# A two-layer perceiver on eight cores: one block for the tail's stages, new load order, spiral convolution as a table of lags

### What does this kernel compute?

```python
x = x + L0_xattn(x, ctx)      # 16 heads of 64, rotary keys, clipped scores, softmax over 1024
x = x + L0_attn(norm(x))      # 16 heads of 16 over 64 tokens, gated
x = L0_ffn(x)                 # 8 experts, top 2, hidden 512, norms inside
x = x + L1_xattn(norm(x), ctx)# 16 heads of 16, softmax over 1024
h0 = norm(x); h = norm(h0) * w + b                       # L1_attn, the spiral stage
y = real(causal_convolution_over_batch(c**n, h) + last * c**(n+1)) * h
x = x + h0 + y + silu(norm(h0 + y) @ w1 + b1) @ w2 + b2
x = L1_ffn(x)                 # 8 experts, top 2, hidden 1024, and a shared expert
```

### Which lines change?

All five stages after `cross_attention_0` return their engine functions, and `program` runs them one after another in a single block, so that no barrier stands between them. Where a stage needs to wait for the one before, a semaphore does it: SyncE waits for `sa_done` before expert 7 and for `x1_done` before experts 5 to 7; the last VectorE operation of each stage is linked.

```diff
+            c.sa_done, c.x1_done = sem("sa_done"), sem("x1_done")
+            stages = []
             with ExitStack() as own:
-                self_attention_0(own, nc, A, sb, sem, c)
+                stages.append(self_attention_0(own, nc, A, sb, sem, c))
...
+            with nc.Block() as block:
+                @block.sync
+                def _(sp):
+                    for stage in stages:
+                        stage[0](sp)
```

```diff
+                if (part, i) == ("key", 2):
+                    dve.wait_ge(bo_loaded, 16)
+                    nc.vector.tensor_tensor(out=x[:], in0=x[:], in1=bo[:].unsqueeze(1).to_broadcast([P, TT, D]), op=ALU.add)
...
+                    if (u, t) == (UNITS - 2, 1):
+                        dve.wait_ge(x_added, TT - 1)
+                        tile_stats(nc, step, x, c.sa_work, slice(0, TT - 1))
...
+    lags = f["lags"]
+    step.link(nc.gpsimd.memset(lags[:], 0.0))
+    flat = lags[:].rearrange("p k b m -> p k (b m)")
+    for n in range(B):
+        first, many = n * (B + 1), B - n
+        step.link(nc.gpsimd.tensor_copy(flat[:, :, first:first + (B + 2) * (many - 1) + 1:B + 2], re[:, n, :].unsqueeze(2).to_broadcast([P, KT, many])))
+    step.link(nc.gpsimd.tensor_copy(lags[:, :, :, B], f["past"][:]))
```

```diff
             load_expert1(sp, A, c, 1)
-            load_columns(3)
-            load_columns(4)
-            for b in range(2, B):
-                load_rows(b)
...
+        for b in (3, 4, 5):
+            load_columns(b)
             sp.dma_start(c.spiral_w1, A["L1_attn_w1"].rearrange("(k p) n -> p k n", p=P)).then_inc(c.spiral_w_loaded, 16)
+        load_rows(2)
+        load_columns(6)
+        load_rows(3)
+        load_columns(7)
+        load_rows(4)
             sp.dma_start(c.spiral_w2, A["L1_attn_w2"].rearrange("(k p) n -> p k n", p=P)).then_inc(c.spiral_w_loaded, 16)
+        for b in (6, 5, 7):
+            load_rows(b)
+        for n in (2, 3, 4):
+            load_expert1(sp, A, c, n)
```

The query operations and products there are made in halves (batches 0 to 3, then 4 to 7); the copies of the second half are awaited only by `score(4)`. The bias products follow `score(0)`. Value products and head sums of batches 0 to 5 stand ahead of `weigh(7)`, those of 6 and 7 at the end:

```diff
+            if b == B - 1:
+                project_values(0, EARLY)
                 weigh(b)
...
+        project_values(EARLY, B)
```

```diff
+    def lag_terms(eng, k):
+        shape = [P, B, NOWN, B + 1]
+        rows = hT[:, k, R:P + NOWN].rearrange("p (m n) -> p n m", n=NOWN).unsqueeze(1).to_broadcast(shape)
+        return eng.tensor_tensor(out=terms[:, k], in0=rows, in1=lags[:, k].unsqueeze(2).to_broadcast(shape), op=ALU.mult)
...
+        step.link(lag_terms(nc.vector, 0))
+        nc.vector.tensor_reduce(out=y[:, 0], in_=terms[:, 0], axis=AX.X, op=ALU.add)
+        dve.wait_ge(late_terms, 1)
+        step.link(nc.vector.tensor_reduce(out=y[:, 1], in_=terms[:, 1], axis=AX.X, op=ALU.add))
```

More of the change, by code:

```diff
@@ L139, in program @@
                     with ExitStack() as own:
[L140 removed]
+                        stages.append(stage(own, nc, A, sb, sem, c))
             c.up["c"], c.down["c"] = (sb(n + "_c", [P, 3 * KT * H1], rest) for n in ("up", "down"))
@@ L179, in norm_stats, with tile_stats, tile_root @@
     work.norms += 1
+def tile_stats(nc, step, src, work, tiles):
+    for t in range(work.tiles)[tiles]:
+        last = nc.vector.bn_stats(work.stats[:, t, :], src[:, t, :])
+    step.link(last)
+    for t in range(work.tiles)[tiles]:
+        last = nc.vector.bn_aggr(work.mv[:, t, :], work.stats[:, t, :])
+    step.link(last)
+    nc.vector.tensor_scalar(work.var[:, tiles], work.mv[:, tiles, 1], EPS, None, ALU.add).then_inc(work.var_ready, 1)
+def tile_root(nc, pool, half, work, tiles, n):
+    pool.wait_ge(work.var_ready, n)
+    nc.gpsimd.tensor_tensor(out=work.rstd[:, tiles], in0=work.var[:, tiles], in1=half[:, tiles], op=ALU.pow).then_inc(work.rstd_ready, 1)
 def norm_apply(nc, dve, dst, src, work):
@@ L1105, in self_attention_0 @@
     outT = sb("sa_outT", [P, KT, 2, R], own)
-    work = NormWork(sb, sem, "sa", own, TT)
+    work = c.sa_work
     top = sb("sa_top", [P, B], own)
@@ new lines, in sync, with gpsimd @@
+    def sync(sp):
+        sp.dma_start(c.rows[:], A["rows"].to_broadcast([P, NROW])).then_inc(rows_loaded, 16)
+        sp.dma_start(c.e0_wgate[:], A["L0_ffn_gate_w"].rearrange("(k p) n -> p k n", p=P)).then_inc(c.e0_small_loaded, 16)
+        sp.dma_start(c.e0_b2[:], A["L0_ffn_b2"]).then_inc(c.e0_small_loaded, 16)
+        sp.dma_start(c.e0_b1[:], A["L0_ffn_b1"]).then_inc(c.e0_b1_loaded, 16)
+        for e in range(E - 1):
+            load_expert0(sp, A, c, e)
+    def gpsimd(pool):
+        tile_root(nc, pool, c.half, work, slice(TT - 1, TT), 2)
+        for s in c.finished:
+            pool.sem_clear(s)
+        step = Chain(pool, pool_step)
+        step.link(nc.gpsimd.memset(spread[:], 1.0))
+        for sign, base in ((1, 0), (-1, HD - 1)):
+            last = nc.gpsimd.affine_select(out=spread[:], in_=spread[:], compare_op=ALU.is_ge, fill=0.0,
+                                           base=base, pattern=[[sign, D]], channel_multiplier=-HD * sign)
+            step.link(last)
+        pool.sem_inc(spread_made, 1)
+        filter_powers(nc, step, c.spiral, c.cols)
@@ L1747, in _, with score @@
-            turn_mix(B - 1)
-            pe.wait_ge(mixT_ready, B)
+        def score(b):
+            pe.wait_ge(rawT_loaded[b % NCOLS], 16 * (b // NCOLS + 1))
+            if b >= 2:
+                pe.wait_ge(exp_done, b - 1)
+            if b == HB:
+                pe.wait_ge(late_qmix_ready, KT)
+            for k in range(KT):
+                for half in range(2):
+                    last = nc.tensor.matmul(score_ps[b % 2][:, half, :], qmix[:, k, b].rearrange("p g r -> p (g r)"),
+                                            rawT[b % NCOLS][:, k, half * 512:half * 512 + 512], start=k == 0, stop=k == KT - 1)
+            last.then_inc(score_mm, 1)
@@ L1753, in _ @@
                 last.then_inc(value_mm, 1)
-            for g in range(KT):
-                keep_clock(nc, ps[:, 7, :], ident, 3 + 2 * g)
-                pe.wait_ge(outT_ready, g + 1)
-                last = nc.tensor.matmul(proj_ps, outT[:, g].rearrange("p a r -> p (a r)"), wo[:, g, :], start=g == 0, stop=g == KT - 1)
-            last.then_inc(proj_mm, 1)
+        score(0)
+        bias_products()
+        score(1)
+        turn_probabilities(0)
+        for b in range(B):
+            if b + 2 < B:
+                score(b + 2)
+            if b + 1 < B:
+                turn_probabilities(b + 1)
+            if b == B - 1:
+                project_values(0, EARLY)
+            weigh(b)
+            if b > 0:
+                turn_mix(b - 1)
@@ L1762, in spiral_1 @@
+        turn_mix(B - 1)
+        project_values(EARLY, B)
+        for g in range(KT):
+            keep_clock(nc, ps[:, 7, :], ident, 3 + 2 * g)
+            pe.wait_ge(outT_ready, g + 1)
+            last = nc.tensor.matmul(proj_ps, outT[:, g].rearrange("p a r -> p (a r)"), wo[:, g, :], start=g == 0, stop=g == KT - 1)
+        last.then_inc(proj_mm, 1)
+    return sync, gpsimd, scalar, vector, tensor
 def spiral_1(own, nc, A, sb, sem, c):
-    ps, ident, re, past = c.ps, c.ident, c.spiral["re"], c.spiral["past"]
+    ps, ident = c.ps, c.ident
@@ new lines, in sync, with gpsimd @@
+    def sync(sp):
+        sp.wait_ge(c.x1_done, 1)
+        for e in range(5, E):
+            load_expert1(sp, A, c, e)
+    def gpsimd(pool):
+        pool.wait_ge(c.x1_done, 1)
+        nc.gpsimd.memset(hT[:, :, P:P + NOWN], 1.0).then_inc(ones_set, 1)
+        pool.wait_ge(vars_ready, 1)
+        nc.gpsimd.tensor_tensor(out=roots[:], in0=vars2[:], in1=c.half[:, 0:2], op=ALU.pow).then_inc(roots_ready, 1)
+        pool.wait_ge(ones_set, 1)
+        pool.wait_ge(hT_ready, KT)
+        lag_terms(nc.gpsimd, 1).then_inc(late_terms, 1)
+        norm_roots(nc, pool, work, c.half, 1)
```

1337 lines of the change are left out of this document (657 added, 680 removed).

### What does the profiler show before the change?

One profiled execution on the slowest core, in us unless ns is written; L12 is line 12 of the kernel. 1 busy time (PEld: TensorE's weight loads), 2 busy tenths in 40 slices (PEclk: granted clock), 3 DMA queues, 4 the chain that ended last, 5 costly groups with the idle time before them and its releaser, 6 DMA issues. The chain is left out here.

```text
span 779.0 us, 11969 instructions; the slowest of 8 cores (773.3 to 779.0 us)
## 1 busy us (share of the span) xinstructions
PE 736.9 (95%) x4314; PEld 583.3 (75%) x4314; DVE 548.1 (70%) x1086; ACT 411.2 (53%) x729; POOL 224.3 (29%) x236
## 2 busy tenths in 40 slices
PE   3999999999999999999999999999999899978897
PEld 1667888888888888888888888887675556657744
DVE  5589799799779879969989986675565433224333
ACT  3757667766656765856776675565222322210331
POOL 2553343443334334324334333331051100000000
PEclk9999999999999999999999999999999999999999
DMA  8500200200010020020001001000089986992910
GB/s 251 170 2 1 55 8 1 62 8 1 8 55 8 2 61 8 0 62 2 8 8 56 8 8 55 8 0 8 8 242 309 305 279 220 298 315 81 326 40 4
DMA packets 56202, 65.27 MB, mean 84 GB/s; under 512 B 14968, under 2 KB 48200, under 8 KB 56016
## 3 DMA queue, kind: packets, MB, share of 16 engines
q1 hardware_dynamic: 56144, 64.52, 27.3%
HBM read 64.38 MB, written 0.13 MB: 83 GB/s over the span
## 5 line engine op out<-in xcount | busy, mean ns | idle before, releaser
L458 POOL TENSOR_TENSOR keys<-kcos,ksin 128x512 f32<-128x512 f32 x128 | 167.6, 1310 | 299.3 <-DVE ksin L637 299.3
L536 ACT ACTIVATE p_hi<-clipped 128x512 fp32r<-128x512 f32 x128 | 81.1, 633 | 167.8 <-DVE clipped L646 167.8
L819 PEld LDWEIGHTS ps<-qblk,keys 128*128 128x128 f32 x1024 | 132.9, 191 | 15.6 <-POOL keys L458 2.5
L819 PE MATMUL ps<-qblk,keys 128*128 128x128 f32 x1024 | 136.1, 276 | 1.7 <-POOL keys L458 1.7
L646 DVE TENSOR_SCALAR clipped<-ps 128x512 f32<-128x512 f32 x128 | 87.6, 684 | 47.9 <-PE ps L819 47.0
L217 PE MATMUL ps<-zT_hi,wk_hi 128*128 128x512 f32 x256 | 112.4, 439 | 1.7 <-DVE kcos L635 1.7
L217 PE MATMUL ps<-p_hi,z_hi 128*128 128x512 f32 x256 | 103.0, 402 | 1.3 <-ACT mix L550 1.2
L218 PE MATMUL ps<-p_lo,z_hi 128*128 128x512 f32 x256 | 101.7, 397 | 0.0
L219 PE MATMUL ps<-p_hi,z_lo 128*128 128x512 f32 x256 | 101.6, 397 | 0.0
L219 PE MATMUL ps<-zT_hi,wk_lo 128*128 128x512 f32 x256 | 100.4, 392 | 0.0
L218 PE MATMUL ps<-zT_lo,wk_hi 128*128 128x512 f32 x256 | 100.2, 392 | 0.0
(11 more groups left out here) (330 smaller groups left out, 929.1 us busy)
## 6 DMA issues: line engine op xcount, KB each, us to landing
room<-in_ctx SPq DMA_DIRECT2D x11, 1024.0 KB, 7.3
x_rawT<-in_ctx_T SPq DMA_DIRECT2D x8, 1024.0 KB, 12.1
up_a<-in_L_ffn_w SPq DMA_DIRECT2D x8, 512.0 KB, 10.0
down_a<-in_L_ffn_w SPq DMA_DIRECT2D x8, 512.0 KB, 12.5
x_raw<-in_ctx SPq DMA_DIRECT2D x4, 1024.0 KB, 13.7
up_a<-in_L_ffn_W SPq DMA_DIRECT2D x3, 1024.0 KB, 11.9
down_a<-in_L_ffn_W SPq DMA_DIRECT2D x3, 1024.0 KB, 11.0
up_c<-in_L_ffn_W SPq DMA_DIRECT2D x3, 1024.0 KB, 15.0
```

The costliest lines, as they stand in the source:

```text
L458: nc.gpsimd.tensor_tensor(out=keys[u % 2][:, t % HALF, (t // HALF) * HS:(t // HALF + 1) * HS], in0=kcos[t % 2][:], in1=ksin[t % 2][:], op= ...
L536: nc.scalar.activation(p_hi[n % NH][:], clipped[n % 2][:], ACT.Exp, scale=DH ** -0.5)
L819: last = nc.tensor.matmul(score_ps[t % 2][:, j * P:(j + 1) * P], keys[u % 2][:, j, t * P:(t + 1) * P], qblk[u % 2][:, j].rearrange("p a n ...
```

### How long did it take before?

| what | us |
|---|---|
| median of 3 runs shown | 791.42 |
| lowest, highest of them | 781.40, 829.95 |
| the profiled execution | 780.74 |
| its span, slowest core (core 4) | 779.0 |
| spans of the eight cores | 773.3 to 779.0 |

### Faster or slower?

Run time went down by 1.5%.

The changed kernel takes 772.4 us (769.9 to 772.41), the kernel before 787.23 as median of its four runs on the same chip (781.4, 783.05, 791.42 and 829.95). Runs in which one die was slowed, as in the last of these four, are left out of every ratio. The ratio is 0.9851, 95% interval 0.9803 to 0.99: 1.5% less, within the 2% of no change. Predicted were 767.9 us and 1.64% less, range 760 to 777. The profiled execution took 772.41 us with a span of 770.7 on core 4, again the slowest; 766.2 was predicted. So the span fell by 8.3 us where 12.9 were predicted, and 4.5 us are to be found. From the 780.74 us at which the sum starts it is only 1.1% less. That the ratio comes so near the forecast of 1.64% is luck: the other runs of the kernel before lay above the profiled one.

What follows compares the result with a forecast made beforehand. After the first stage's 565 us, a chain through five short stages (214 us), not one engine, was taken to set the time. Terms summed to -12.9 from 780.74, giving 767.9 us, range 760 to 777.

Steps and rivals of the forecast that it cites:

- bo and statistics: First stage: `bo` addition moved to the start costs +0.8, last addition saves 0.46; statistics in unit 14 hidden, 0.
- Head of `self_attention_0`: Start of `self_attention_0`: transposes still start behind the fillers but run unhindered, 1.1 instead of 1.40 us: -0.31.
- Barrier into `experts_0`, and expert 7: Border into `experts_0`: barrier gone, -0.25; earlier work meets the load of expert 7, +0.5 given back.
- Into `cross_attention_1`: Border from `experts_0`: without the barrier, statistics follow the last addition by 0.05 us and q products start earlier: -3.7.
- Load order: Loads in `cross_attention_1`: new order removes waits for late rows, -6.4 if all are in time; some late, +0.8.
- End of the stage: End of `cross_attention_1`: from the product of batch 6 to xo, 13.2 us instead of 14.1: -0.9.
- One norm: Spiral stage: one norm instead of two, at 1.90 us plus 0.1 for a second variance: -1.85.
- Convolution: Spiral stage: convolution as a table of lags, h to gated product 4.1 to 4.5 us instead of 5.2: -0.7.
- The upper bound (+2.2): Worst end for the spiral stage's convolution: GpSimd's product at three times the assumed price, +2.2 us.
- The slower rival: Fewer spiral-stage fillers idle TensorE; clock falls to 1.2 GHz and stays for `experts_1`: +19 us, 787 in all; chance 0.04.

Runs made afterwards that it cites:

- all four kernels: The changed kernel with, in turn, the load of bias rows cut; that and 11 fillers; both products on GpSimd; barriers back: ratios 0.9926, 0.9905, 0.9947, 0.9938.
- f2_rows_fillers: The changed kernel with the load of bias rows cut and 11 fillers instead of 8 at the head of `experts_0`; 774.67 to 776.95 us, ratio 0.9905.

### Why the prediction came out as it did

- **bo and statistics** (+0.8 - 0.46, cover 0). The start addition costs 0.35, not 0.8, and the last one saves 0.4 to 0.5: together nearly nothing. Shown. Core 4 is 0.89 us later for a reason of its own.
- **Head of `self_attention_0`** (-0.31). Right, -0.4 on six cores; on cores 1 and 4 the load of the rows took it back. The prediction asked about one load, expert 7, and not about the one at the queue's head. That it was late just on core 4 is partly bad luck: in the experiments with the load whole the stage took longer on one core alone (25.20 us, both products on GpSimd).
- **Barrier into `experts_0`, and expert 7** (-0.25 + 0.5). This is the step that failed, by 2.66 us on core 4. Two things went wrong in it. The load was named in kind and undersized: 0.5 us was taken, and core 4 waited 1.47 us for it and lost 1.8 more to the clock that fell behind the wait. On core 4 that is all of the loss. The other one carries cores 1, 3, 5 and 7, which no load held and which lost 1.6 or 3.3 us: the prediction priced the barrier as a gap and asked only which load would be met. It didn't lay the 8 fillers against the time of h, as it did at `self_attention_0`: against the addition that ends the stage they start 0.9 us sooner and h comes 0.2 sooner, so the 0.77 us that had stood ahead of the fillers came to stand behind them. That this brings the clock down is shown by the late, the 11 and the 15 fillers.
- **Into `cross_attention_1`** (-3.7). -3.8 on core 4. But this was that core's own: before, the eight cores took 3.3 to 7.3 us from the end of one stage to the q products, a mean of 4.6, and now 2.95, so the mean gain is 1.6. The sign that the prediction gave for it, the q products about 4 us after the end of `experts_0`, does not fit its own term: 6.7 less 3.7 is 3.0, which is what came.
- **Load order** (-6.4 + 0.8). On core 4, from score of batch 2 to the end of weigh(6): 58.6 to 53.7 us, so 4.9 less (the terms behind the -6.4, two times 2.16 and 2.0, add up to 6.3). One load late, rows 5, as feared, for 1.31 us. Undoing it alone costs 6.6.
- **End of the stage** (-0.9). 14.1 to 13.1 us.
- **One norm** (-1.85). -1.98.
- **Convolution** (-0.7). -0.1. The mechanism was right, the term was mis-sized: 0.76 was taken for a product whose rows stand 32 bytes apart, which costs 1.22, and the hold of GpSimd came on top. The upper bound (+2.2) covered it.
- **The slower rival**, a fall of the clock in the spiral stage that stays in `experts_1`: not in the changed kernel's profile. Its first half exists, on single cores of most of the experiments and on seven of eight with both products on GpSimd, for up to 1.9 us. A fall to 1.2 GHz that stays in `experts_1` was in none. A lower clock there was: 0.81 on cores 0 and 1 with the 15 fillers, for 7.4 us, a third level that the rival did not name. The clock fell in `experts_0`, where the prediction had no rival for it.

The prediction's time was off by 4.5 us; 4.6 is the sum of the misses in the table. The sum was made for one core of one execution. That core 4 was the slowest again, and that its own -3.7 us lay in that sum, is chance: over the eight cores the mean span fell from 776.3 to 767.7 us, by 8.6.

### What carries over to other kernels?

When a barrier or a wait goes, lay every filler group behind it against the time of the data that it bridges: fillers belong next to the work, and a group that now ends early is worse than the barrier was. Price terms on all cores, not on the slowest alone, which is slowest partly by its own bad luck. Before pricing a product with a rearranged operand, look which operand's innermost step is large, and put the small step where the engine works that the others wait for. Here that was GpSimd: its product fell from 2.36 to 1.42 us, and the 0.45 us more on VectorE did not undo it.

### What was not expected of the hardware?

- 0.77 us of idle TensorE brings the clock down behind 1.95 us of fillers (20 of 48 cores), 0.76 and 1.01 to 1.98 us ahead of them do not (none of 16, in the kernel before and with the barriers back).
- A fall costs 1.6 or 3.3 us of a 29 us stage on most of the cores where it comes.
- On the second chip, cores 0 to 3 gained 4 to 6 us from all four kernels and cores 4 to 7 8 to 10. In the profiles the former show long stretches at a granted clock of 0.81, neither of the two levels, as here on core 2 with the edits of f2_rows_fillers. It comes by pairs of cores: with the loads cut, cores 0 and 1 stood at 0.81 from 700 to 712 and cores 2 and 3 at 1.00. Why it came there was not tried.

```profile
704.00:708.00 4.00, 4.00 (x28) 3.84 (x28) 1.90 (x7) 0.00 (x0) 0.11 (x1) 0.81 0.00 0
```
